# Two graph layers in one kernel: chunks built in groups of three instead of two, and the batch loop written out

### What is the reference?

```python
# x: (8, 2048, 64), adj: (8, 2048, 2048), U: (2048, 16), float32; LN: layer norm over the last axis
A = sigmoid(U @ U.T)
K = 0.5 * (adj + swapaxes(adj, -1, -2)) * A[None]
d = rsqrt(maximum(K.sum(axis=-1), 1e-12))
K = K * d[:, :, None] * d[:, None, :]
x = LN(x + w_scale * einsum('bnm,bmc->bnc', K, x))
x = LN(x + einsum('bmn,bmo->bno', adj, einsum('bnf,fo->bno', x, weight)) + bias)
```

### What does the change do?

The column-sum bank becomes a third bank for turned blocks, and the bank of the turned sums a third bank for gates, chosen by the chunk's number modulo three. The windows and VectorE take chunk 0 alone and then 13 groups of three; `BEHIND` is spread anew over these groups with the same 17 pieces in all. TensorE's very first build keeps its order by pairs. New waits guard the shared banks: the column sums wait for all adds, the turned sums for all multiplies, and the gate of chunk 2 for the last reads of the turned output of the batch before. The loop over batches is written out on all five engines.

```diff
-BEHIND = (1, 0, 0, 1, 1, 1, 1, 1, 1, 1, 1, 1, 1, 1, 1, 1, 1, 1, 1, 0)
+BEHIND = (1, 0, 1, 1, 1, 2, 1, 1, 2, 1, 1, 2, 2, 1)
...
+def chunk_groups(chunks):
+
+    return [[0]] + [list(range(c, c + 3)) for c in range(1, len(chunks), 3)]
...
     n = IN_MIX + LEAD
+    groups = chunk_groups(chunks)
     plan = [("piece", IN_MIX), ("piece", IN_MIX + 1), ("turn", 0)] + [("piece", k) for k in range(IN_MIX + 2, n)]
-    for c in range(0, len(chunks), 2):
-        plan += [("chunk", c), ("chunk", c + 1), ("gate", c), ("gate", c + 1)]
-        for _ in range(BEHIND[c // 2]):
+    for group, behind in zip(groups, BEHIND):
+        plan += [("chunk", c) for c in group] + [("gate", c) for c in group]
+        for _ in range(behind):
             plan.append(("piece", n))
             n += 1
...
+        turn_banks = [ps_t[:, 0, :], ps_t[:, 1, :], ps_c[:, :]]
+        gate_banks = [ps_a[:, 0, :], ps_a[:, 1, :], ps_v[:, :]]
...
-            with sp.Fori(0, B // 2 - 1) as t:
+            for t in range(B // 2 - 1):
                 behind_the_mix(2 * t + 1, t, 1)
...
-                buf = c % 2
+                bank = turn_banks[c % 3]
                 if first_of_row[j] == c:
                     pe.wait_ge(adj_in[place(j, par)], loads(j, b, t, 1))
-                if c >= 2:
-                    pe.wait_ge(sum_done, NCH * b + c - 1)
+                if c >= 3:
+                    pe.wait_ge(sum_done, NCH * b + c - 2)
                 for k, i in enumerate(blocks):
-                    last = pe.transpose(ps_t[:, buf, k * P:(k + 1) * P],
+                    last = pe.transpose(bank[:, k * P:(k + 1) * P],
                                         rows[:, place(i, par), j * P:(j + 1) * P], ident[:, :])
...
-                if c < 2:
-                    if not (isinstance(b, int) and b == 0):
+                if c >= 3:
+                    pe.wait_ge(k_done, NCH * b + c - 2)
+                elif not (isinstance(b, int) and b == 0):
+                    if c < 2:
                         pe.wait_ge(y_out, G * b)
-                else:
-                    pe.wait_ge(k_done, NCH * b + c - 1)
-                pe.matmul(ps_a[:, c % 2, 0:w], u_left[:, j * P:(j + 1) * P], u_right[:, g * CW:g * CW + w],
+                    else:
+                        pe.wait_ge(n0_step, N0_STEPS * (G * b - 1) + Y_READ)
+                pe.matmul(gate_banks[c % 3][:, 0:w], u_left[:, j * P:(j + 1) * P], u_right[:, g * CW:g * CW + w],
                           start=True, stop=True).then_inc(gate_ready, 1)
...
                 if j == ONES_FROM:
                     pe.wait_ge(acc_step, SUMMED * (b + 1))
+                    pe.wait_ge(sum_done, NCH * (b + 1))
...
                 pe.wait_ge(col_out, b + 1)
+                pe.wait_ge(k_done, NCH * (b + 1))
...
-                    act.activation(ps_a[:, c % 2, 0:w], ps_a[:, c % 2, 0:w], ACT.Sigmoid).then_inc(gate_done, 1)
+                    act.activation(gate_banks[c % 3][:, 0:w], gate_banks[c % 3][:, 0:w], ACT.Sigmoid).then_inc(gate_done, 1)
...
-                    dve.tensor_tensor(k, k, ps_t[:, c % 2, 0:w], ALU.add).then_inc(sum_done, 1)
+                    dve.tensor_tensor(k, k, turn_banks[c % 3][:, 0:w], ALU.add).then_inc(sum_done, 1)
...
-                    dve.scalar_tensor_tensor(k, k, 1.0, ps_a[:, c % 2, 0:w], ALU.mult, ALU.mult,
+                    dve.scalar_tensor_tensor(k, k, 1.0, gate_banks[c % 3][:, 0:w], ALU.mult, ALU.mult,
                                              accum_out=row_sums[:, j, g:g + 1]).then_inc(k_done, 1)
-                for c in range(0, NCH, 2):
-                    add(c)
-                    add(c + 1)
-                    multiply(c)
-                    multiply(c + 1)
+                for group in chunk_groups(chunks):
+                    for c in group:
+                        add(c)
+                    for c in group:
+                        multiply(c)
...
```

More of the change, by code:

```diff
@@ L340, in _ @@
             column_sums(1, 1)
-            with pool.Fori(0, B // 2 - 1) as t:
+            for t in range(B // 2 - 1):
                 column_sums(2 * t + 2, 0)
@@ L533, in _ @@
             window(0, 0, 0)
-            with pe.Fori(0, B // 2 - 1) as t:
+            for t in range(B // 2 - 1):
                 mix_batch(2 * t + 1, t, 1, True)
@@ L624, in _ @@
             spread_out(0)
-            with act.Fori(0, B // 2 - 1) as t:
+            for t in range(B // 2 - 1):
                 mix_batch(2 * t + 1, True)
@@ L809, in _ @@
             degrees(1, 0, 1)
-            with dve.Fori(0, B // 2 - 1) as t:
+            for t in range(B // 2 - 1):
                 mix_batch(2 * t + 1, 1, True)
```

### What does the profiler show before the change?

How to read it: one execution, slowest core, us unless ns; L and a number is a source line. 1 busy time by engine, 2 the same in 40 slices (tenths; PEclk the granted TensorE clock), 3 DMA queues, 4 the chain that set the end, 5 groups by cost and what they waited for, 6 DMA issues and landing times.

```text
span 976.0 us, 17773 instructions
## 1 busy us (share of the span) xinstructions
PE 914.9 (94%) x5114; PEld 422.9 (43%) x5152; DVE 668.3 (68%) x2017; ACT 349.0 (36%) x694; POOL 240.2 (25%) x230
## 2 busy tenths in 40 slices
PE   4779999999999999999999999999999999999985
PEld 3434444444443544445444444434444354444521
DVE  5964389674996559764696829956498655977425
ACT  4423434332442434334343333424243243433400
POOL 1820047000650008200281004700065000820000
PEclk8989999999999999999999999999999999999998
DMA  8934796477845787467964679647784578733810
GB/s 342 390 159 118 214 341 234 173 205 240 329 155 212 218 304 261 125 229 209 362 227 163 205 239 336 218 178 200 251 322 152 218 222 307 251 105 96 249 45 21
DMA packets 98244, 215.34 MB, mean 221 GB/s; under 512 B 40672, under 2 KB 53088, under 8 KB 81760
## 3 DMA queue, kind: packets, MB, share of 16 engines
q1 hardware_dynamic: 97696, 214.07, 64.5%
q10 hardware_dynamic: 448, 0.07, 0.0%
HBM read 209.91 MB, written 4.19 MB: 219 GB/s over the span
## 4 chain that ended last, share of the span: by engine, by line
PE 82%; DVE 11%; issue 3%; DMA 2%; ACT 1%; SPq 0%; another core or an unknown queue 0%; DVEq 0%
PE ps_a L431 26%; PE ps_o L466 18%; PE ps_t L406 13%; PE ps_t L357 12%; PE ps_a L370 5%; PE ps_v L453 2%; DMA rows<-in_adj 2%; PE ps_o L478 2%; DVE rows L664 2%; DVE rows L656 1%; PE ps_c L383 1%; PE ps_o L485 1%; PE ps_c L378 1%; DVE shared L697 1%; ACT ps_a L559 1%
## 5 line engine op out<-in xcount | busy, mean ns | idle before, releaser
L336 POOL TENSOR_TENSOR shared<-shared,rows 128x512 f32<-128x512 f32 (+2 forms) x224 | 239.5, 1069 | 620.4 <-DVE rows L664 604.6
L466 PE MATMUL ps_o<-rows,xs 128*64 128x512 f32 x1024 | 258.4, 609 | 4.3 <-DVE xs L730 3.3
L559 ACT ACTIVATE ps_a<-ps_a 128x512 f32<-128x512 f32 (+2 forms) x320 | 152.3, 516 | 247.3 <-PE ps_a L370 211.7
L656 DVE TENSOR_TENSOR rows<-rows,ps_t 128x512 f32<-128x512 f32 (+2 forms) x320 | 179.6, 602 | 9.2 <-PE ps_t L357 6.6
L664 DVE SCALAR_TENSOR_TENSOR rows<-rows,ps_a 128x512 f32<-128x512 f32 (+2 forms) x320 | 182.1, 603 | 3.0 <-ACT ps_a L559 1.4
L357 PE MATMUL ps_t<-ident,rows 128*128 128x128 f32 x1088 | 159.7, 286 | 22.5 <-DVE rows L656 16.1
L357 PEld LDWEIGHTS ps_t<-ident,rows 128*128 128x128 f32 x1088 | 119.0, 143 | 136.8 <-DVE rows L656 106.8
L431 PE MATMUL ps_a<-rows,shared 128*64 128x512 f32 (+3 forms) x704 | 168.2, 514 | 6.8 <-DVE shared L697 4.6
L406 PEld LDWEIGHTS ps_t<-ident,rows 128*128 128x128 f32 x960 | 103.9, 141 | 101.2 <-issue 55.6
L406 PE MATMUL ps_t<-ident,rows 128*128 128x128 f32 x960 | 144.4, 282 | 0.0
L719 DVE TENSOR_TENSOR square<-ps_v,d_out 128x256 f32<-128x256 f32 x32 | 13.5, 423 | 165.5 <-PE ps_v L453 165.5
(11 more groups left out here) (78 smaller groups left out, 504.0 us busy)
## 6 DMA issues: line engine op xcount, KB each, us to landing
rows<-in_adj SPq DMA_DIRECT2D x128, 1024.0 KB, 6.9
rows<-in_adj SPq DMA_DIRECT2D x224, 256.0 KB, 5.3
rows<-in_adj SPq DMA_DIRECT2D x32, 192.0 KB, 3.3
xs<-in_x SPq DMA_DIRECT2D x8, 512.0 KB, 6.8
rows<-in_adj SPq DMA_DIRECT2D x32, 128.0 KB, 2.5
out<-xs SPq DMA_DIRECT2D x7, 512.0 KB, 4.8
rows<-in_adj SPq DMA_DIRECT2D x32, 64.0 KB, 2.0
out<-xs SPq DMA_DIRECT2D x2, 256.0 KB, 2.6
```

The lines of the kernel that those rows point to most:

```text
L336: pool.tensor_tensor(acc, acc, rows[:, place(j, par), g * CW:g * CW + w], ALU.add).then_inc(acc_step, 1)
L466: last = pe.matmul(ps_o[C * q:C * q + C, h, :], xs[:, par, m, :], rows[:, place(m, par), g * CW:(g + 1) * CW], start=(m == spread_order[0] ...
L559: act.activation(ps_a[:, c % 2, 0:w], ps_a[:, c % 2, 0:w], ACT.Sigmoid).then_inc(gate_done, 1)
L656: dve.tensor_tensor(k, k, ps_t[:, c % 2, 0:w], ALU.add).then_inc(sum_done, 1)
```

### What were the times without the change?

| | before |
|---|---|
| time, median of three runs | 975.99 us (973.36 to 976.98) |
| the profiled execution: its time, its span | 977.85 us, 976.0 us |
| PE (TensorE matmul) busy | 914.9 us, 94% |
| DVE (VectorE) busy | 668.3 us, 68% |
| ACT (ScalarE) busy | 349.0 us, 36% |
| POOL (GpSimd) busy | 240.2 us, 25% |
| the chain that ended last | PE 82%, DVE 11%, issue 3%, DMA 2%, ACT 1% |
| granted TensorE clock, mean | 0.983 of full speed |

### What was expected?

The prediction took a ring of TensorE and VectorE to bound the six full periods. Its terms, -3.5 + 1.4 - 1.9 - 0.8 = -4.8 us, gave 971.2 us, between 964 and 978 us.

### What happened to the run time?

Run time went up by 6.2%.

The changed kernel takes 1035.45 us (median of four runs, 1029.93 to 1039.2) against 974.67 us, the median of four runs of the kernel before: a ratio of 1.0617, 95% interval 1.0561 to 1.0673. It is slower by 60.8 us, far outside the predicted range.

A forecast was written before the change was run, and what follows sets the result against it.

The forecast's parts named there:

- The strongest way to slower: In two of the last three groups, TensorE's extra pieces starve VectorE 1.3 us a window: 9 us, 982 us; slower 0.14.
- the third banks: In the build's seven windows, they save VectorE's own waiting on its chain: about 0.5 us each, 3.5 us.
- The waits ahead of the column sums: The first eight column-sum multiplies move behind the last add: 0.2 us a window, 1.4 us lost.
- the jumps back: Between batches in the loop: writing it out removes two jumps, 1.3 + 0.6 = 1.9 us saved.
- other work on registers: In the loop over batches: writing it out saves 0.8 us, a guess that no row separates.

### Why was the prediction wrong?

**The main cause.** The kernel is 60.8 us slower because pieces of the second layer, which also release the row slots for the next batch's loads, now run too late for the rows that the build needs. A row can be loaded once its two pieces have run. The load of row 15 took 4.9 us from issue to landing before and after the change, so this load didn't get slower; it was issued too late. The old order left at least three pieces between the release of a row and its first chunk, and row 15 landed 1.8 us ahead of its transposes. The new order has the same 17 pieces, but leaves one or two for rows 11 to 15. TensorE works in order: it stands at the chunk whose row hasn't landed, and the pieces that would release the next rows stand behind it. Its waits for loads rose from 3.7 to 43.1 us. Most of the loss is this idle time: between the two profiled spans, 52.1 us apart, TensorE's idle time rose by 44.0 us and its busy time by 8.1 us. The cause is shown from both sides: the changed kernel with two pieces moved ahead of the build, and nothing else, takes 977.81 us and waits 2.6 us for loads; the kernel before with the same 17 pieces moved later, to leave each row the number of pieces that the change leaves it, takes 1048.35 us (one run) and waits 48.9 us.

**The step that failed.** The prediction was a gain of 4.8 us, to 971.2 us. It added up the work of TensorE and VectorE in the window and counted a piece only as work for TensorE. It treated `BEHIND` as filler for idle time, and had no term for what a piece releases: with the pieces moved later, that term was 39.4 us more of waits for loads. None of the rows it read showed when a load was issued or landed. The change of places was in the diff, and the loads' margin of 1.8 us in the trace before. The Trainium skill, on the page "Perfetto Trace Analysis" (Optimization Strategy), says to look in each gap for the instruction that updates the semaphore waited for, and to see how it could start sooner; here the row's load updates it, and the load waits in its turn for the second piece that reads the row's slot. The same page of the Trainium skill (DMA Instruction — HWDGE) says that the span shown for the issue of a transfer leaves out the movement of the data. The trace agrees: the issue of row 15 is shown with 0.33 us, its landing comes 4.91 us after its start.

**The clock.** The prediction counted no loss of clock. Behind a wait of 3.22 us for row 15 the granted clock was 0.50 for 5.8 us, the lower level of 1.2 GHz, and eight multiplies took 3.67 us instead of 1.94 us. In each of the seven windows there is a wait of 3.2 to 3.3 us for this row; the clock fell in four of them and stayed at 1.00 in the other three. Busy time of TensorE rose by 8.1 us over the span. The Trainium skill, "TensorE: Matmul & The Clock Gate" (What's actually happening), says that the clock is throttled by default and that activity releases it; the trace agrees in so far as the clock fell to 0.50 at a wait and came back to 1.00 while TensorE worked.

**The strongest way to slower.** The way to a slower kernel that the prediction named had the right place, the groups with two pieces near the end, and the wrong mechanism: VectorE was to starve behind too much work on TensorE, for 1.3 us a window and 982 us in all. VectorE did starve, for 8.3 us in one window, but there TensorE stood idle for loads for 5.6 us, where too much work would have kept it busy. Its excess of work was also put too high, at over a microsecond: with two pieces behind a group, 12 transposes, 3 gates and the pieces come to some 4.0 us of TensorE by the trace of the fastest kernel (1.36 + 0.74 + 1.87), against 3.6 us for VectorE's six operations 0.60 us apart.

**What groups of three are worth.** The prediction gave the third banks 0.5 us a window, from VectorE's idle column, and the groups nothing of their own. For the banks this was about right: with third banks and pairs a build, from VectorE's first add to the end of its last multiply, took 44.1 us (246.48 to 290.60) against 44.7 us before. The groups were missed. With the two pieces moved ahead of the build they cost time, 45.3 us a build: ScalarE clears the buffer of the column sums, for 1.89 us, behind the gate of chunk 1, and as chunk 1 had moved into the second group, the clear held VectorE for 1.63 us; the prediction had no term for that. With the clear moved behind chunk 0 too, the kernel takes 960.08 us, ratio 0.9857 (0.9828 to 0.9886), and a build 42.8 us, 1.9 us less than before. In the idle column only 0.5 us of this shows (1.1 us before, 0.6 us now). The rest shows in the starts: in pairs, the first multiply waits for its sigmoid and starts 0.65 us after the second add, while back-to-back adds start 0.60 us apart; in groups of three it starts after 0.60 us. Third banks with pairs keep the 0.65 us, so it is the order and not the banks that removes it. Added up over one build, what the starts lag behind those of undisturbed operations falls from 1.0 to 0.2 us ahead of the first multiplies, from 1.5 to 0.7 us ahead of adds that follow a multiply, and from 0.3 us to nothing ahead of the other multiplies, which makes up the 1.9 us.

**The waits ahead of the column sums.** The bank of the column sums now also holds turned blocks, so the sums wait for the last add. The prediction put this at 0.2 us a window. In the kernel at 960.08 us the sums of a batch reach VectorE 2.57 us after its last multiply, against 2.45 us before (293.53 less 291.08): 0.1 us, about right. With third banks and pairs the same stretch was 3.1 us (293.72 less 290.60), 0.7 us more, which takes back what the banks gave there.

**The loop.** The prediction gave the written-out loop 1.9 us for the jumps back and 0.8 us, called a guess, for other work on registers. The loop written out alone gave a ratio of 0.9954 (0.9933 to 0.9976), 3.8 us by the medians: the right direction, somewhat more. From one batch to the next, the kernel before took 116.80 us with the first jump and 115.87 us with the second, against 115.18 us without one, so 2.3 us for the jumps; with the loop written out it is 114.87 to 115.24 us. No run shows that the rest is work on registers: in the two traces the very first build, ahead of the loop, already differs by 1.5 us (47.80 and 46.29 us). The Trainium skill, "Runtime: NRT & Kernel Launch" (Instruction fetch mechanics), says that a taken branch to code outside the fetched pages has to wait for a fetch of it; the trace shows the gap at the first jump, 1.26 us between the last scaled input and the first mixing multiply, and 0.04 us there with the loop written out, but not the fetch.

### What carries over to other kernels?

Before filler work is moved within a window, look at what it releases: count, for each buffer, how much work lies between its release and its next use, and compare that with the time from issue to landing. An engine that works in order turns a late load into a later release of the next one: here a lead of one or two pieces at rows 11 to 15 brought three to five waits in every window. When groups are regrouped, look also for work tied to a chunk's number, as the clear was here, and read start-to-start distances beside the idle column.

### What did the runs show of the hardware?

After 3.22 us without work the granted TensorE clock stood at 0.50 for 5.8 us, though TensorE worked for 5.76 us of them; in the same trace it stayed at 1.00 behind waits of 3.25 and 3.29 us. Spans of back-to-back VectorE operations of 0.68 us start 0.60 us apart, so a hold of 0.05 us leaves no idle time in the profile.
